# Layer norm and projection before attention: where in a pair of chunks a block's statistics and its normalisation stand

## The diff under test

The statistics of block 2 are put ahead of the loop. In the loop the even chunk then normalises the block two ahead, whose statistics are there already, and the odd chunk takes the statistics of the block three ahead; ScalarE's square roots move with them. The same instructions run, the same number of times.

```diff
--- before.py
+++ after.py
@@ -1603,8 +1603,8 @@
                 above(act, s["v_ready"], n - 1)
                 nc.scalar.copy(ct[n % 2][:], p_c[n % 2][:, 0:CH]).then_inc(s["c_copied"], 1)
 
-            root(0)
-            root(1)
+            for m in range(3):
+                root(m)
             copy_xt(0)
             copy_xt(1)
             copy_compressed(0)
@@ -1627,8 +1627,8 @@
                 for name in "qk":
                     act.wait_ge(s["rest_" + name], ONE + n + 1)
                     nc.scalar.copy(parts[name][u][:, 1, :, :], rest[name][u][:]).then_inc(s["second_" + name], 1)
-                if u == 0 and n // 2 + 2 < NBLK:
-                    root(n // 2 + 2)
+                if u == 1 and n // 2 + 3 < NBLK:
+                    root(n // 2 + 3)
 
         @block.vector
         def _(dve):
@@ -1663,8 +1663,9 @@
             normalise(0)
             statistics(1)
             normalise(1)
+            statistics(2)
             for n in range(NCH):
-                u, ahead = n % 2, n // 2 + 2
+                u, ahead = n % 2, n // 2 + 2 + n % 2
                 for name in "qk":
                     dve.wait_ge(s["first_" + name], ONE + n + 1)
 
@@ -1673,9 +1674,9 @@
                                                    ALU.mult, ALU.subtract).then_inc(s["rest_" + name], 1)
                 if ahead < NBLK:
                     if u == 0:
+                        normalise(ahead)
+                    else:
                         statistics(ahead)
-                    else:
-                        normalise(ahead)
                 for name in "qk":
                     dve.wait_ge(s["second_" + name], ONE + n + 1)
                     nc.vector.tensor_tensor(parts[name][u][:, 2, :, :], rest[name][u][:], parts[name][u][:, 1, :, :],
```

## The program it belongs to

```python
def _layernorm(x, axis=-1, eps=1e-05):
    m = jnp.mean(x, axis=axis, keepdims=True)
    v = jnp.var(x, axis=axis, keepdims=True)
    return (x - m) / jnp.sqrt(v + eps)

def _L0_attn_b_ref(x, W_dq, W_uq, W_dkv, W_uk, W_uv, W_o):
    c_q = x @ W_dq
    Q = (c_q @ W_uq).reshape(Bx, Sx, N_HEADS, D_K)
    c_kv = x @ W_dkv
    K = (c_kv @ W_uk).reshape(Bx, Sx, N_HEADS, D_K)
    V = (c_kv @ W_uv).reshape(Bx, Sx, N_HEADS, D_K)
    ...                                   # causal softmax attention, out @ W_o

x = x + _L0_attn_a_ref(_layernorm(x), ...)
x = x + _L0_ffn_ref(_layernorm(x), ...)
x = x + _L0_attn_b_ref(_layernorm(x, axis=-1), ...)     # the change is in this one
x = x + _L0_ffn_ref(_layernorm(x), ...)
```

## The kernel as it stood

| | us |
|---|---|
| time, median of 3 runs (3658.79 to 3666.66) | 3664.04 |
| the profiled execution: its own time | 3667.2 |
| the profiled execution: its span in the trace | 3665.4 |
| busy in that span: TensorE / VectorE / ScalarE / GpSimd | 3222.3 / 2965.7 / 1571.4 / 676.9 |
| first of a chunk's rests of q on VectorE in this stage begins at | 1468.38 |
| last third part of k on VectorE in this stage begins at | 1558.13 |

### Profiler output for the unedited kernel

How to read it: one execution, slowest core, us unless ns; L and a number is a source line. 1 busy time by engine, 2 the same in 40 slices (tenths; PEclk the granted TensorE clock), 3 DMA queues, 4 the chain that set the end, 5 groups by cost and what they waited for, 6 DMA issues and landing times. The chain is left out here.

```text
span 3665.4 us, 75919 instructions
## 1 busy us (share of the span) xinstructions
PE 3222.3 (88%) x29442; PEld 2260.5 (62%) x29442; DVE 2965.7 (81%) x8984; ACT 1571.4 (43%) x2146; POOL 676.9 (18%) x353
## 2 busy tenths in 40 slices
PE   3998479999999986779999999997379999999997
PEld 2886358778787875623333333333257787878786
DVE  5443699999999995678888888881589999999996
ACT  1221244444444431625666565664144444444441
POOL 0000023333333332020000000000013333333333
PEclk6999699999999998979999999998599999999999
DMA  5534600000000001661212112003700000000000
GB/s 175 193 104 141 204 8 10 19 10 19 10 19 10 19 10 40 196 104 38 48 37 42 32 33 48 6 7 102 245 10 10 10 19 10 19 18 12 19 7 16
DMA packets 203794, 190.52 MB, mean 52 GB/s; under 512 B 49910, under 2 KB 182326, under 8 KB 203062
## 3 DMA queue, kind: packets, MB, share of 16 engines
q1 hardware_dynamic: 201526, 184.22, 18.4%
q10 hardware_dynamic: 1920, 1.57, 0.3%
HBM read 121.05 MB, written 64.29 MB: 51 GB/s over the span
## 5 line engine op out<-in xcount | busy, mean ns | idle before, releaser
L521 PE MATMUL f_p_route<-f_x_w,f_y_hot 128*128 128x64 f16 x8192 | 899.2, 193 | 87.0 <-DVE f_weighted L793 75.5
L545 PE MATMUL f_p_out<-f_kout,f_hidden 128*128 128x256 f16 x6144 | 856.3, 274 | 17.8 <-POOL f_hidden L450 16.4
L534 PE MATMUL f_p_hid<-f_xtc,f_kin_t 128*128 128x256 f16 x6144 | 854.2, 273 | 5.9 <-ACT f_hidden L633 5.8
L450 POOL TENSOR_TENSOR f_hidden<-f_weighted,f_hidden 128x1024 f16<-128x1024 f32 x256 | 612.8, 2394 | 1278.2 <-DVE f_x_w L783 1273.9
L1998 DVE TENSOR_REDUCE at_part_max<-at_p_ring 128x1 f32<-128x512 f32 (+3 forms) x1280 | 706.1, 603 | 117.2 <-PE at_p_ring L1869 74.7
L521 PEld LDWEIGHTS f_p_route<-f_x_w,f_y_hot 128*128 128x128 f16 x8192 | 691.6, 98 | 136.4 <-issue 110.8
L545 PEld LDWEIGHTS f_p_out<-f_kout,f_hidden 128*128 128x128 f16 x6144 | 602.7, 98 | 197.9 <-issue 118.6
L1979 ACT ACTIVATE at_prob<-at_p_s 128x1024 f32<-128x1024 f32 (+3 forms) x640 | 546.5, 895 | 381.2 <-PE at_p_s L1919 191.0
L534 PEld LDWEIGHTS f_p_hid<-f_xtc,f_kin_t 128*128 128x128 f16 x6144 | 601.8, 98 | 79.3 <-issue 9.7
L638 ACT CAST f_hidden<-f_weighted 128x1024 f16<-128x1024 f32 x256 | 343.3, 1341 | 582.1 <-DVE f_weighted L793 582.1
L633 ACT ACTIVATE f_hidden<-f_p_hid 128x512 f32<-128x512 f32 x512 | 301.6, 595 | 439.3 <-PE f_p_hid L534 438.3
(11 more groups left out here) (252 smaller groups left out, 3208.0 us busy)
## 6 DMA issues: line engine op xcount, KB each, us to landing
at_q<-qk SPq DMA_DIRECT2D x42, 256.0 KB, 4.5
at_k<-qk SPq DMA_DIRECT2D x42, 256.0 KB, 4.3
f_ln_xin<-x SPq DMA_DIRECT2D x16, 512.0 KB, 6.2
xt<-f_ln_xt SPq DMA_DIRECT2D x32, 256.0 KB, 5.9
f_kin_t<-kin_t SPq DMA_DIRECT2D x8, 1024.0 KB, 7.9
f_xt_in<-xt SPq DMA_DIRECT2D x32, 256.0 KB, 2.8
f_kout<-kout_parts SPq DMA_DIRECT2D x8, 1024.0 KB, 8.3
f_xres<-x SPq DMA_DIRECT2D x32, 256.0 KB, 2.7
```

The lines of the kernel that those rows point to most:

```text
L450: nc.gpsimd.tensor_tensor(lo, weighted[s % WR], hi, ALU.subtract).then_inc(lo_ready, 1)
L521: last = nc.tensor.matmul(p_route[:, t, :], y_hot[:, s % HR, t // PAIR, :, t % PAIR], x_w[:, s % HR, half, t // PAIR, :, t % PAIR], start= ...
L534: last = nc.tensor.matmul(p_hid[g % 2][:, xp % 2, :], kin_t[:, a, dh, xp * P:(xp + 1) * P], xt[slot][:, b, dh, :], start=i % 6 == 0, stop= ...
L545: last = nc.tensor.matmul(p_out[:, u, :], parts[slot][:, xp, u * P:(u + 1) * P, a], kout[:, b, xp, :], start=g == 0 and i == 0, stop=xp == ...
```

## On the chip

The edit hardly moved the run time (-0.34%).

The changed kernel takes 3650.91 us (median of 7 runs, 3647.52 to 3654.22) against 3661.30 us before (7 runs, 3657.74 to 3666.66): ratio 0.9966, 95% interval 0.9956 to 0.9976, so 10.4 us less, between 8.8 and 16.1. The profiled execution has its own time of 3650.96 us and a span of 3649.2 us.

The account below looks back on a forecast made before the run. The loop's first twelve chunks are bound by a chain through VectorE's late normalisation, not by an engine; six pairs at 10.2 us each, instead of 75.55 us together, give back about 14 us: 3650 us, between 3641 and 3659.

Parts of the forecast that it names:

- this wait and this chain: First twelve chunks: even chunk's transposes, compression and q projection wait for VectorE's odd-chunk normalisation; TensorE waits 20.5 us, which should go.
- The loop would give back about 14 us, with six pairs of chunks at 10.2 us each: Loop's first twelve chunks: six pairs took 75.55 us; at 10.2 us each they give back about 14 us, 0.4% of the kernel.
- The statistics of one block move ahead of the loop, into 7.02 us of idle time on VectorE: Ahead of the loop: one block of statistics moves into an idle time of 7.02 us; the change adds no work.
- TensorE and the DMA engines would hold VectorE up at times: Loop pairs: TensorE at 8.3 and DMA at 8.4 us per pair come within some ten per cent of the new pace.
- A pair without a wait is 9.46 us on VectorE: Loop: VectorE's pair of chunks without its 3.65 us of idle time; as only bound, six pairs take 56.8 us, 18.8 less.
- The loads, issued one chunk ahead instead of two, might come too late: Loop statistics: loads land after 4.0 us; five loads each 4 us late would eat the gain, ending at about 3668 us.

## Review

### Why the prediction was right, and which terms were off

The main cause of the measured 10.4 us is that TensorE no longer waits, in every even chunk, for a block that VectorE normalised only in the odd chunk before it. With five of the six waits put back into the changed kernel, and nothing else, its loop over the chunks took 84.57 us instead of 72.86 (89.75 before the change), and the kernel 3662.38 us, as long as before (ratio 1.0001), for the time ahead of the loop was still 4.2 us longer than in the kernel before.

The prediction named this wait and this chain. It forecast 14 us less, which is 3650 us from the median of 3664.04 known then; measured were 10.4 us less, from 3661.30 over more runs, and 3650.91. That the time came out within 1 us is luck in part: the earlier median stood 2.7 us higher, and two errors in the sum, 2.9 and 4.6 us (the first two points below), went opposite ways. In the trace the stage gave back 12.3 us.

- *The loop would give back about 14 us, with six pairs of chunks at 10.2 us each.* It gave 16.9. Five pairs took 10.03 us each; the sixth, whose statistics had moved ahead of the loop, 9.33; and the chunks behind them 0.8 us less than before. Mechanism right, size 2.9 us too small.
- *The statistics of one block move ahead of the loop, into 7.02 us of idle time on VectorE; no cost was set for them.* This step failed. VectorE did have the time, but ScalarE got that block's square root ahead of the first copy of the loop, and that copy waited for it: finished transposes lay from 1453.00 to 1458.44 us. The lead-in, from VectorE's first instruction in the stage to its first in the loop, grew from 21.78 to 26.38 us. With that one square root put behind the first copies it was 21.47 us and the kernel took 3645.8 us. The prediction looked at the engine that received the work, and not at the queue of the engine that it hands its result to. The copy started 0.11 us after the root did, and 5.4 us after its own data were there. The Trainium skill, "TensorE: Matmul & The Clock Gate", section "Architectural detail: the array is 16× 32×32, not 1× 128×128", says that ScalarE takes its instructions strictly first in, first out; the trace agrees.
- *TensorE and the DMA engines would hold VectorE up at times.* Half right. It was the stores, by way of a buffer: ScalarE waited 11.0 us in all for stores of two chunks earlier to leave it. With a third buffer those waits were gone, a pair took 9.29 us, and within the first five pairs VectorE was left with 0.2 us of waits in all, so TensorE held nothing up there.
- *A pair without a wait is 9.46 us on VectorE.* A little too long: the first five pairs of the kernel with three buffers, with the same work in each, took 9.29.
- *The loads, issued one chunk ahead instead of two, might come too late.* They landed after 4.5 us instead of 4.0, and no statistics in the loop waited for one. The price set on this was also slightly off: five loads 4 us late each on 3650 us make 3670, not 3668.

What the prediction didn't have is TensorE's clock. In the kernel before, behind four of the six waits, the q projection ran at a granted clock that fell to 0.50 (1.2 GHz) and took 1.69 to 1.91 us, against 1.03 us at 1.00 (2.4 GHz) behind the other two, and it stood in the chain that VectorE waited for. Keeping TensorE busy during the waits with 7 unread products each, and leaving the waits as they were, shortened the six pairs from 75.55 to 68.81 us. So of the 16.05 us that the change gained there, some 6.7 are the clock that came back with the wait's end, and most of the other 9.3 the wait itself. The same page of the Trainium skill says, in "What's actually happening", that the half rate is the engine's default and activity lifts it; the rows agree as far as they go, for with the waits filled the clock stayed at 1.00 through all six pairs.

### What to carry to other kernels

When an engine waits at the start of every second turn for something that another makes late in the turn before, move the making one turn earlier: here it cost one chunk of the loads' lead and no added work, and TensorE, no longer waiting, kept its full clock as well. When work is moved ahead of a loop, follow its result into the next engine's queue: an instruction that waits there holds everything behind it, ready or not. And when one wait goes, look for the buffer that the faster pace now finds full.

### What the runs showed of the hardware that was not expected

The lower clock came after the idle time, not in it, and not after each. In the kernel before, TensorE stood idle six times for 3.42 us. Behind the first and the fifth time the granted clock stayed at 1.00; behind the other four it fell to 0.50. Nothing in these runs shows what told them apart. In the fourth, the clock was still 1.00 in the first microsecond of the work that followed (1515 to 1516 us), 0.58 and 0.50 in the next ones, and 1.00 again by 1520 us. There the transposes and the compression right behind the idle time still took 0.66 and 1.04 us, and the projections of q and k paid, with 1.88 and 1.90; behind the other three the compression took 1.57 to 1.91 us already.

An f32 product of 128x128 by 256 columns shows as two matrix instructions of 0.22 us each at full clock (24 in 5.34 us for 12 products), which is why 12 products didn't fit into 3.42 us where 7, in 3.19 us, did.
